# Down-projection weights split during the first attention, GpSimd's share of the last stage given to VectorE and ScalarE, weight splits of 512 columns

**Profiler page.** How to read it: one execution, slowest core, us unless ns; L and a number is a source line. 1 busy time by engine, 2 the same in 40 slices (tenths; PEclk the granted TensorE clock), 3 DMA queues, 4 the chain that set the end, 5 groups by cost and what they waited for, 6 DMA issues and landing times.

```text
span 161.0 us, 2948 instructions; the slowest of 8 cores (155.6 to 161.0 us)
## 1 busy us (share of the span) xinstructions
PE 136.9 (85%) x1061; PEld 86.8 (54%) x1061; DVE 106.6 (66%) x333; ACT 71.3 (44%) x138; POOL 65.4 (41%) x65
## 2 busy tenths in 40 slices
PE   7874999588849939968999779998999999979872
PEld 2363795222425513533547337996777876644761
DVE  2547196299966897796305965945987573384992
ACT  3028233810637746446660366441225668807200
POOL 8124056998940675600000450579910000650920
PEclk9995599999987995999999999999999999999999
DMA  4899979980735200000000000488000001100001
GB/s 132 186 286 318 323 217 240 241 200 9 265 63 172 94 0 3 1 2 5 1 4 0 0 0 0 126 257 205 5 1 7 3 0 45 30 0 0 2 0 65
DMA packets 11697, 14.12 MB, mean 88 GB/s; under 512 B 2306, under 2 KB 9602, under 8 KB 11682
## 3 DMA queue, kind: packets, MB, share of 16 engines
q1 hardware_dynamic: 10946, 11.97, 26.6%
q0 software_dynamic: 736, 1.97, 4.7%
HBM read 7.82 MB, written 0.26 MB: 50 GB/s over the span
## 4 chain that ended last, share of the span: by engine, by line
PE 51%; DVE 22%; DMA 14%; issue 4%; ACT 3%; SPq 2%; POOL 1%; DVEq 0%; ACTq 0%
PE bank L886 16%; PE bank L969 8%; DVE bank L721 8%; PE bank L950 8%; PE bank L915 7%; DMA wv_whole<-in_wv_t 6%; DMA qp<-mrow 4%; DMA kp<-probs 4%; DVE act_hi L865 3%; PE bank L953 3%; DVE quot L745 2%; PE bank L897 2%; PE bank L1180 2%; PE bank L1041 1%; DVE ot L741 1%
## 5 line engine op out<-in xcount | busy, mean ns | idle before, releaser
L593 ACT ACTIVATE probs<-bank 128x512 f32<-128x512 f32 x60 | 34.2, 599 | 27.1 <-PE bank L953 26.9
L721 DVE CUSTOM_DVE_ANT_0 bank<-bank,past_all 128x384 f32<-128x384 f32 (+2 forms) x64 | 29.5, 514 | 9.9 <-PE bank L915 9.9
L904 PE MATMUL bank<-ones_bf 128*128 128x512 bf16 x71 | 22.2, 420 | 3.2 <-DVE mcol L721 1.3
L915 PE MATMUL bank<-kp,qp 96*128 96x384 bf16 (+2 forms) x64 | 16.7, 323 | 6.4 <-DVE mcol L721 4.3
L953 PE MATMUL bank<-future,ident_bf 128*128 128x128 bf16 (+1 forms) x128 | 20.5, 214 | 0.0
L950 PE MATMUL bank<-qp,kp 98*128 98x384 bf16 (+2 forms) x64 | 18.0, 327 | 2.8 <-DMA qp<-mrow 2.6
L721 DVE CUSTOM_DVE_ANT_0 bank<-bank,past_own 128x512 f32<-128x512 f32 (+3 forms) x32 | 14.7, 519 | 7.8 <-PE bank L915 7.8
L969 PE MATMUL bank<-probs,vaug 128*32 128x256 f32 (+5 forms) x256 | 16.9, 378 | 0.0
L886 PE MATMUL bank<-h_t,wqk 128*128 128x512 f32 (+1 forms) x48 | 12.6, 428 | 2.5 <-ACT h_t L608 2.3
L915 PEld LDWEIGHTS bank<-kp,qp 96*128 96x128 bf16 x64 | 5.1, 102 | 17.6 <-DVE mcol L721 10.9
L953 PEld LDWEIGHTS bank<-future,ident_bf 128*128 128x128 bf16 x128 | 12.8, 102 | 2.5 <-issue 1.4
(11 more groups left out here) (143 smaller groups left out, 265.2 us busy)
## 6 DMA issues: line engine op xcount, KB each, us to landing
kp<-probs SPq DMA_DIRECT2D x12, 128.0 KB, 4.5
kp<-probs POOLq DMA_DIRECT2D x12, 128.0 KB, 4.6
qp<-probs SPq DMA_DIRECT2D x10, 128.0 KB, 4.8
wqk_whole<-in_wqk_t SPq DMA_DIRECT2D x2, 512.0 KB, 9.5
wrow_sb<-in_wrows SPq DMA_DIRECT2D x1, 1024.0 KB, 11.5
win_whole<-in_win_t SPq DMA_DIRECT2D x1, 1024.0 KB, 11.9
wup_whole<-in_wup_t SPq DMA_DIRECT2D x1, 1024.0 KB, 7.2
wdown<-in_wdown_t SPq DMA_DIRECT2D x1, 1024.0 KB, 7.3
```

The source lines that it names most:

```text
L593: act.activation(probs[:, n % RING, :], bank[2 + n % 3][:, :], ACT.Exp, scale=SCALE).then_inc(A.exp_done, 1)
L721: ins = dve.tensor_tensor_reduce(seen, seen, past[:, T - width:T], 1.0, NEG, ALU.add, ALU.max, mcol[:, g % 2, place:place + 1])
L904: pe.matmul(to[:, :], ones_bf[:, :], ones_bf[:, :].unsqueeze(1).to_broadcast([P, T // P, P]), start=True, stop=True)
L915: mm = pe.matmul(MAX[i % 3][row:row + rows, at:at + width], queries(A)[0:KROWS, h, q:q + rows], kp[0:KROWS, h, 0:width], start=True, stop= ...
```

**Timings so far.**

- time, median of 3 runs: 162.37 us (160.55 to 165.55)
- profiled execution, its own time: 162.83 us
- its span on the slowest core (core 1), and on all cores: 161.0 us; 155.6 to 161.0 us
- busy: TensorE, VectorE, ScalarE, GpSimd: 136.9, 106.6, 71.3, 65.4 us
- chain of work that ended last, by engine: TensorE 51%, VectorE 22%, DMA 14%, ScalarE 3%, GpSimd 1%
- first attention's exponentials (by the timeline): 41.2 to 83.6 us
- projection and norms: 85 to 98 us
- second attention's end, last stage: 144.6 us; 145 to 158.7 us
- GpSimd in the last stage: three products of 128x512, gate times up: 5.1 us
- GpSimd idle between its last weight split and the norms: 67.1 to 89.6 us

**Computes.**

```python
mod = (_silu(L0_c) @ L0_wmod).reshape(4, 6, 1, -1)          # sa, ca, ga, sb, cb, gb
h = _layernorm(x) * (1 + ca) + sa
x = x + ga * attention(h, W_attn, W_proj)                   # causal, 16 heads of 16
h = _layernorm(x) * (1 + cb) + sb
x = x + gb * ffn(h)                                         # x is (4, 512, 256)

def ffn(hidden_states):
    attn = _attention(_rmsnorm(hidden_states, ln1_w), Wq, Wk, Wv, Wo)
    mod = MOD_SCALE * jnp.tanh(attn @ A)                    # A is 256x16, B is 16x1024
    h = _rmsnorm(hidden_states, ln2_w)
    gate = silu(h @ W_in_base.T + mod * (h @ A) @ B)
    up = h @ W_up_base.T                                    # 1024 channels
    return hidden_states + gate * up @ W_down.T
```

**Change tried.** The low parts of `wqk2`, `win` and `wup` are made by GpSimd in pieces of 128x512, each as soon as ScalarE has rounded that piece; `wv2` and the `A` matrix keep one instruction each. The down weights are scaled by `gb` (four pieces of 128x512), rounded (ScalarE, after steps 32, 34, 36 and 38 of the first attention's 40) and reduced to their low part (GpSimd, four pieces) before the norms of the second block, instead of during the second attention. Their high part lies in the space of `wqk1`, which is free by then, and `gate` and `act_lo` move to the space of `wqk2`. In the last stage VectorE forms the unrounded product, ScalarE rounds a copy of it, VectorE subtracts; GpSimd does nothing there. TensorE takes the low part's products of one pair of chunks behind the high part's products of the next pair.

```diff
--- before.py
+++ after.py
@@ -45,7 +45,7 @@
 EARLY_FFN, FFN_RAMP, FFN_STEPS = 3, (2, 5, 8, 11), (1, 4)
 
 WARM_ITEMS, NORM_WARM = (42, 46), (2, 4)
-WDOWN_STEPS = (9, 11, 13, 15)
+WDOWN_STEPS = (32, 34, 36, 38)
 PV_LAG = 2
 LAND_LAG = {"first": 7, "second": 8}
 BLK = 32
@@ -189,7 +189,7 @@
         wdown_at = next_place()
         wdown = sb("wdown", [P, FC, C])
 
-        wdown_hi = alias("wdown_hi", [P, FC, C], F32R, wqk2_at, 0)
+        wdown_hi = alias("wdown_hi", [P, FC, C], F32R, wqk1_at, 0)
         wdown_lo = alias("wdown_lo", [P, FC, C], F32R, wdown_at, 0)
         wo_sb = sb("wo_sb", [P, KC, C])
         woa = sb("woa", [P, KC, P])
@@ -236,9 +236,9 @@
         h_whole = alias("h_whole", [P, KC, T], F32, xn_at, 0)
         g_t = sb("g_t", [P, 2, KC, TO], F32R)
         attn_t = sb("attn_t", [P, KC, T])
-        gate = alias("gate", [P, FC, TO], F32, wqk1_at, 0)
+        gate = alias("gate", [P, FC, TO], F32, wqk2_at, 0)
         act_hi = alias("act_hi", [P, FC, TO], F32R, win_at, 0)
-        act_lo = alias("act_lo", [P, FC, TO], F32R, wqk1_at, 0)
+        act_lo = alias("act_lo", [P, FC, TO], F32R, wqk2_at, 0)
         up = alias("up", [P, FC, TO], F32, wrow_at, 0)
         ha = alias("ha", [P, TO], F32, sign_at, 0)
         modt = alias("modt", [P, TO], F32, sign_at, TO)
@@ -370,7 +370,6 @@
         zb_full = sem("zb_full")
         silu_ready = sem("silu_ready")
         act_ready = sem("act_ready")
-        last_act_ready = sem("last_act_ready")
         act_hi_ready = sem("act_hi_ready")
         act_lo_ready = sem("act_lo_ready")
         down_full = sem("down_full")
@@ -522,10 +521,15 @@
                 ins = pool.tensor_copy(quarters(a_whole[:, k, :]), a_raw[:, k, :].unsqueeze(1).to_broadcast([P, 4, R]))
             ins.then_inc(a_laid, 1)
 
-            for (w, whole), chunks in zip(((wqk2, wqk2_whole), (wv2, wv2_whole), (win, win_whole), (wup, wup_whole),
-                                           (a_parts, a_whole)), (2, 3, 7, 11, 12)):
-                pool.wait_ge(w2_hi_ready, chunks)
-                pool.tensor_tensor(w[:, 1, :, :], whole[:, :, :], f32(w[:, 0, :, :]), ALU.subtract).then_inc(w2_ready, 1)
+            rounded = 0
+            for w, whole, cuts in ((wqk2, wqk2_whole, 1), (wv2, wv2_whole, 0), (win, win_whole, F // T), (wup, wup_whole, F // T),
+                                   (a_parts, a_whole, 0)):
+                blocks = [(slice(k, k + 1), slice(n * T, (n + 1) * T)) for k in range(KC) for n in range(cuts)]
+                for k, cols in blocks or [(slice(0, KC), slice(0, whole.shape[2]))]:
+                    rounded += 1
+                    pool.wait_ge(w2_hi_ready, rounded)
+                    ins = pool.tensor_tensor(w[:, 1, k, cols], whole[:, k, cols], f32(w[:, 0, k, cols]), ALU.subtract)
+                ins.then_inc(w2_ready, 1)
 
             pool.wait_ge(w2_hi_ready, 14)
             for n, g in enumerate((1, 3)):
@@ -535,6 +539,16 @@
                 pool.tensor_tensor(b_parts[rows, :], b_raw[rows, :], f32(b_parts[rows, :]), ALU.subtract).then_inc(w2_ready, 1)
 
             pool.wait_ge(w2_ready, 7)
+
+            pool.wait_ge(wdown_landed, 16)
+            for n in range(len(WDOWN_STEPS)):
+                at = slice(2 * n, 2 * n + 2)
+                pool.tensor_tensor(wdown[:, at, :], wdown[:, at, :], mod_row[:, GB].unsqueeze(1).to_broadcast([P, 2, C]),
+                                   ALU.mult).then_inc(wdown_scaled, 1)
+            for n in range(len(WDOWN_STEPS)):
+                at = slice(2 * n, 2 * n + 2)
+                pool.wait_ge(wdown_hi_ready, n + 1)
+                pool.tensor_tensor(wdown_lo[:, at, :], wdown[:, at, :], f32(wdown_hi[:, at, :]), ALU.subtract).then_inc(wdown_ready, 1)
 
 
             for n in range(2):
@@ -551,19 +565,6 @@
                                ALU.mult).then_inc(base_step, 1)
             pool.wait_ge(base_step, 1)
             pool.tensor_tensor(base_own[:, :, :], base_own[:, :, :], x1_own[:, :, :], ALU.add).then_inc(base_step, 1)
-            pool.wait_ge(wdown_landed, 16)
-            pool.wait_ge(base_step, 2)
-            pool.tensor_tensor(wdown[:, :, :], wdown[:, :, :], mod_row[:, GB].unsqueeze(1).to_broadcast([P, FC, C]),
-                               ALU.mult).then_inc(wdown_scaled, 1)
-
-            pool.wait_ge(wdown_hi_ready, len(WDOWN_STEPS))
-            pool.tensor_tensor(wdown_lo[:, :, :], wdown[:, :, :], f32(wdown_hi[:, :, :]), ALU.subtract).then_inc(wdown_ready, 1)
-
-            for p in range(FC // 2 - 1):
-
-                pool.wait_ge(act_hi_ready, p + 1)
-                at = slice(2 * p, 2 * p + 2)
-                pool.tensor_tensor(gate[:, at, :], gate[:, at, :], up[:, at, :], ALU.mult).then_inc(act_ready, 1)
 
         @block.scalar
         def _(act):
@@ -632,10 +633,16 @@
             for n in range(EARLY_PIECES):
                 round_piece(n)
 
-            def between(n):
-                n = EARLY_PIECES + (n - PIECE_START) // 2 if n >= PIECE_START and (n - PIECE_START) % 2 == 0 else len(pieces)
+            def between(step):
+                ahead = step - PIECE_START
+                n = EARLY_PIECES + ahead // 2 if ahead >= 0 and ahead % 2 == 0 else len(pieces)
                 if n < len(pieces):
                     round_piece(n)
+                if step in WDOWN_STEPS:
+
+                    act.wait_ge(wdown_scaled, WDOWN_STEPS.index(step) + 1)
+                    at = slice(WDOWN_STEPS.index(step) * 2, WDOWN_STEPS.index(step) * 2 + 2)
+                    act.copy(wdown_hi[:, at, :], wdown[:, at, :]).then_inc(wdown_hi_ready, 1)
 
             attention(first, between)
 
@@ -684,20 +691,27 @@
             def keep_ffn_after(n):
                 if n in FFN_STEPS:
                     keep_ffn(FFN_SOON + FFN_STEPS.index(n))
-                if n in WDOWN_STEPS:
-
-                    act.wait_ge(wdown_scaled, 1)
-                    at = slice(WDOWN_STEPS.index(n) * 2, WDOWN_STEPS.index(n) * 2 + 2)
-                    act.copy(wdown_hi[:, at, :], wdown[:, at, :]).then_inc(wdown_hi_ready, 1)
 
             attention(second, keep_ffn_after)
 
             act.wait_ge(mod_full, 1)
             act.activation(modt[:, :], MOD[:, 0:TO], ACT.Tanh).then_inc(mod_ready, 1)
-            for p in range(FC // 2):
+
+            def silu(p):
                 act.wait_ge(zb_full, p + 1)
                 act.activation(gate[:, 2 * p:2 * p + 2, :], ZB[p][:, :].rearrange("p (f n) -> p f n", f=2), ACT.Silu
                                ).then_inc(silu_ready, 1)
+
+            def act_high(p):
+                at = slice(2 * p, 2 * p + 2)
+                act.wait_ge(act_ready, p + 1)
+                act.copy(act_hi[:, at, :], gate[:, at, :]).then_inc(act_hi_ready, 1)
+
+            silu(0)
+            for p in range(1, FC // 2):
+                silu(p)
+                act_high(p - 1)
+            act_high(FC // 2 - 1)
 
         @block.vector
         def _(dve):
@@ -859,19 +873,21 @@
             dve.wait_ge(z_step, 2)
             dve.tensor_tensor(zt[half, :], z_full[half, :], f32(zt[half, :]), ALU.subtract).then_inc(z_ready, 1)
 
-            for p in range(FC // 2):
+            def act_whole(p):
+                at = slice(2 * p, 2 * p + 2)
                 dve.wait_ge(silu_ready, p + 1)
+                dve.tensor_tensor(gate[:, at, :], gate[:, at, :], up[:, at, :], ALU.mult).then_inc(act_ready, 1)
+
+            def act_low(p):
                 at = slice(2 * p, 2 * p + 2)
-                dve.tensor_tensor(act_hi[:, at, :], gate[:, at, :], up[:, at, :], ALU.mult).then_inc(act_hi_ready, 1)
-            dve.wait_ge(act_hi_ready, FC // 2)
-            dve.tensor_tensor(gate[:, FC - 2:FC, :], gate[:, FC - 2:FC, :], up[:, FC - 2:FC, :], ALU.mult).then_inc(last_act_ready, 1)
-            for p in range(FC // 2):
-                if p < FC // 2 - 1:
-                    dve.wait_ge(act_ready, p + 1)
-                else:
-                    dve.wait_ge(last_act_ready, 1)
-                at = slice(2 * p, 2 * p + 2)
+                dve.wait_ge(act_hi_ready, p + 1)
                 dve.tensor_tensor(act_lo[:, at, :], gate[:, at, :], f32(act_hi[:, at, :]), ALU.subtract).then_inc(act_lo_ready, 1)
+
+            act_whole(0)
+            for p in range(1, FC // 2):
+                act_whole(p)
+                act_low(p - 1)
+            act_low(FC // 2 - 1)
             dve.wait_ge(base_landed, 16 * SHARE)
             for q in range(SHARE):
                 dve.wait_ge(down_full, q + 1)
@@ -1170,17 +1186,30 @@
                 mm.then_inc(zb_full, 1)
             keep_warm(DOWN[0], 3)
 
-            pe.wait_ge(wdown_ready, 1)
-            for act_part, ready, w_parts in ((act_hi, act_hi_ready, (wdown_hi, wdown_lo)), (act_lo, act_lo_ready, (wdown_hi,))):
-                for f in range(FC):
-                    pe.wait_ge(ready, f // 2 + 1)
+            pe.wait_ge(wdown_ready, len(WDOWN_STEPS))
+            def down(act_part, w_parts, p, first_use, last_use):
```

(19 more changed lines are left out.)

**After the run.** New time over old: 0.9847, so faster.

The changed kernel takes 159.54 us (median of 21 runs, 157.94 to 164.73), the kernel before 163.58 us in as many runs (160.55 to 165.80). The ratio is 0.9847, with a 95% interval of 0.9814 to 0.9881: 1.5% faster. The ratio compares only the faster executions, because both kernels also have a slower state, so it is not the ratio of the two medians (0.975). The profiled execution has a span of 158.3 us on its slowest core, which is core 7; it was core 1 before.

What follows compares the result with a forecast made beforehand. VectorE, held up by GpSimd, was taken to bound the kernel where the change acts in the second half. The terms -0.9 - 2.3 - 0.9 + 0.6 + 1.0 = -2.5 us gave 159.6 us as likeliest, range 157.0 to 162.2.

Steps and rivals of the forecast that it cites:

- In the last stage VectorE is slow only because GpSimd works beside it; 2.3 us: Last stage: VectorE's rounded products took 1.2 us each beside GpSimd, its instructions take about 0.62 after; saves 2.3 us.
- The 3.06 us quotients at the second attention's end are worth only TensorE's wait of 0.87 us: Second attention's end: the quotients' hold-up goes, but TensorE waited only 0.87 us for the transposed result; saves 0.9 us.
- The first quotients of the first attention give 0.9 us: First attention: quotients at 56.79 us took 1.85 us behind one long GpSimd split; shorter pieces give about 0.9 us.
- The scaling of the down weights costs 0.6 us at the second quotients: First attention: the scaling falls on the next quotients, at 69.95 us; about 0.6 us lost.
- The roundings between the last exponentials cost 1.0 us: First attention's end: four roundings delay the last exponential by about 2 us and TensorE's last products by about 1.0 us.
- A little less time at the low clock may come on top: First attention: less time at TensorE's lower clock, seen at 0.81 from 58 to 67 us, as a possible unsized extra gain.
- The strongest way to a slower kernel, GpSimd's queue holding up the norms: First attention: roundings and GpSimd pieces queued before the norms delay exponentials and quotients 4 to 6 us; near 164 us.

**Why the forecast total was met, and which of its steps were not.**

The forecast took 2.5 us off the time before, and the measured ratio of 0.9847 is 2.5 us of 162 to 164. That the total was met is luck in part: two terms missed by 1.7 us each, in opposite directions. So is the meeting of the times, 159.6 us forecast and 159.54 measured: the sum gives 159.9 us from the 162.37 us known then, and the median of all runs of the kernel before was 163.58 us beside the change. The main cause of the gain is that GpSimd no longer holds VectorE up: in the last stage, where the time from the low-rank matmuls to the end of the down matmuls fell from 10.75 to 8.64 us, and at the first quotients of the first attention, where 2.63 us went. The down weights' move took 3.1 us of that back in the first attention and returned 0.74 us in the second. Point by point:

- *In the last stage VectorE is slow only because GpSimd works beside it; 2.3 us.* Right in mechanism, 2.11 us in size. With nothing done but GpSimd's three products given to VectorE, VectorE's twelve products and subtractions of 128x512 took 0.62 us each, where its products had taken 1.2 us beside GpSimd, and the stage got 1.35 us shorter, although VectorE had three more to do. The other 0.76 us belong to the new division of the work, ScalarE's rounding and TensorE's order together. The kernel before with the whole new last stage and nothing else had the full 2.1 us.
- *The 3.06 us quotients at the second attention's end are worth only TensorE's wait of 0.87 us.* Right: they fell to 0.29 us, and the stretch around them by 0.74 us, not by 2.8.
- *The first quotients of the first attention give 0.9 us.* The mechanism was right, the term mis-sized: it was 2.6 us. The quotients gave 1.13 us. The other 1.5 us were TensorE's matmuls at half clock behind them, on 7 of 8 cores before, on 1 after. With the pieces of 512 columns as the only edit, this stretch fell from 13.25 to 10.61 us. Something the forecast did not have came with them: near the first attention's end TensorE had waited for the row maxima's transport, and the stretch around that wait took 2.40 to 5.64 us on 11 of 24 cores with whole instructions and at most 2.31 us on 40 cores with pieces; the reason is open.
- *The scaling of the down weights costs 0.6 us at the second quotients.* This term was the most mis-sized by its factor: it was 2.25 us. The quotients were held up by 0.76 us, as foreseen, and TensorE, less busy meanwhile, fell to half clock on 7 of 8 cores behind them, where it had kept full clock before. On the one core that kept it, the slowest of that execution, the stretch to the last row maximum took 7.5 us, against 9.0 on the others and 6.73 before. So the median overstates what this term cost the slowest core in that execution. With one wait added to the changed kernel, so that the scaling starts behind those quotients, the stretch was 6.73 us on all 8 cores, none lost its clock there, and the kernel ran at 0.969 of the kernel before (0.963 to 0.975), where the change has 0.985.
- *The roundings between the last exponentials cost 1.0 us.* 0.89 us: the last exponential ended 1.65 us later, counted from the third quotients' transpose, and TensorE's other products filled the rest.
- *A little less time at the low clock may come on top.* Hardly: from the first quotients to the end of the first attention the low clock adds up, over the eight cores, to 30.7 us before and 27.3 us after. The stall moved by some 10 us, and the low clock with it. The two mis-sized terms have the same origin and opposite signs: the gain was 1.7 us larger than forecast, the loss 1.65 us. So the total was met although the account of the first attention was not.
- *The strongest way to a slower kernel, GpSimd's queue holding up the norms.* It did not come: the last low part was done at 85.4 us, and GpSimd's first instruction for the norms started at 89.7 us, when VectorE's statistics released it.

The terms that the traces give are -2.63 + 2.25 + 0.89 - 0.13 - 0.74 - 2.11 = -2.5 us. The -0.13 is within what that stretch varies from kernel to kernel (36.9 to 37.5 us). Two parts of the change earn the net gain: the pieces and the last stage. The third part, the move of the down weights, costs 2.25 + 0.89 - 0.74 = 2.4 us: with the weights left in the second attention the kernel ran at 0.971 of the kernel before (0.965 to 0.978). What makes the move bad is mostly where its scaling falls, since one wait takes 2.25 us of the 2.4 back.

**What to carry to other kernels.**

Where a VectorE instruction with two SBUF inputs stands on the chain, a GpSimd instruction of the kind seen here that runs at that moment is paid by VectorE to its end; cut it into pieces, or better, order it behind. When a stall of 1 us falls where TensorE is already half idle, price it with the granted clock of the stretch behind it, not by its own length: here 0.76 us became 2.25. When work is moved, measure that move alone, since a total that is met can hide two parts that cancel.

**What the runs showed of the hardware that was not expected.**

Which of VectorE's instructions wait for GpSimd depends on their operands. In the same stretch beside GpSimd's instruction the reciprocal (one SBUF input) took 0.25 us and the row maxima with a PSUM input 0.7 us for 128x512, as they did without it, while the quotients (two SBUF inputs) took 1.85 and not 0.42 us, up to 0.3 us behind that instruction's end. At the second attention's end they took 3.06 and not 0.29 us, up to 0.14 us behind it. GpSimd's instruction in the first attention, with VectorE's quotients running from 56.79 to 58.64 us on the same core:

```profile
53.83 4.53 POOL L528 TENSOR_TENSOR wup<-wup_whole,wup 128x2048 fp32r<-128x2048 f32 x1 [7.76 <-ACT wup L630]
```

This agrees with the Trainium skill, page "SBUF — State Buffer", section "Who interferes with whom": a VectorE instruction with two SBUF inputs contends with a GpSimd instruction that reads SBUF, and the port pair they contend for is locked, not shared.

In all the profiles here the granted clock has two levels, 1.00 and 0.50 of full speed (2.4 and 1.2 GHz), and which of them a core gets behind a stall differs from core to core of one execution. Where the clock fell behind the second quotients, the stretch of the first attention took 9.0 us, where it did not 7.5. The Trainium skill, page "TensorE: Matmul & The Clock Gate", section "What's actually happening", says that the clock is throttled by default and released by activity; the rows of core 4 agree in so far as both falls came within or behind a stretch in which TensorE was little busy (0.55 and 0.76 us, then 0.52 and 1.35 us, in two stretches of 2 us each). What decides which core loses it behind the same stall stays open. What a core did earlier may be part of it: with pieces of 512 columns, none of the 11 cores whose clock had already been low somewhere between 44 and 54 us, ahead of the stall, lost it behind the first quotients, and 12 of the other 29 did.
